# Host layouts in long runs per partition, and scratch of numerators and values by chunk, in a two-layer graph kernel on eight cores

## What was changed

No arithmetic is changed; only where bytes lie in DRAM, the access patterns of the transfers, and the on-chip layout of the numerators that come back. The host hands x, xT and adjT in order chunk, partition, tile or block, column, and the weights in order partition, block, column, so that a partition reads one run of 8 KB where it read runs of 2 KB (x, xT, weight, WT, Wo, and the adjacency, whose strip per partition came as four rows of 512) or of 256 B (Wqs, Wks, Wvs). Three groups of four weight transfers become one transfer each. The scratch of numerators is kept by chunk, partition, head, tile: a store goes from four runs of 256 B per partition to one of 1 KB, a load from four of 2 KB to one of 8 KB. The scratch of values is kept by chunk: a store goes from eight runs of 1032 B per partition to one of 8256 B, and a load per head from one of 8256 B to eight of 1032 B.

```diff
@@ front
-                sp.dma_start(x[c], xT_v[:, :, c * CW:(c + 1) * CW]).then_inc(x_in[c], 16)
+                sp.dma_start(x[c], xT[c]).then_inc(x_in[c], 16)
-            sp.dma_start(wT, WT.rearrange("(k p) n -> p k n", p=P)).then_inc(folded_in, 16)
+            sp.dma_start(wT, WT).then_inc(folded_in, 16)
...
-                pool.dma_start(k.strips[0][:, g * TC:(g + 1) * TC, :], strip_v[:, g, :, 0:CW])...
+                pool.dma_start(k.strips[0][:, g * TC:(g + 1) * TC, :], adjT[0, :, g * TC:(g + 1) * TC, :])...
@@ gat
-                sp.dma_start(k.own_x1, y_v[:, 0:TC, :]).then_inc(own_in, 16)
-                sp.dma_start(k.own_x, x_v[:, 0:TC, :]).then_inc(own_in, 16)
+                sp.dma_start(k.own_nums, scr.y[0]).then_inc(own_in, 16)
+                sp.dma_start(k.own_x1, x[0]).then_inc(own_in, 16)
...
-                for kb in range(KB):
-                    sp.dma_start(k.own_w[:, kb], Wqs[:, kb * P:(kb + 1) * P, :].rearrange("h p f -> p h f")).then_inc(own_w_in, 16)
+                sp.dma_start(k.own_w.rearrange("p k h f -> p k (h f)"), Wqs).then_inc(own_w_in, 16)
...
-                sp.dma_start(y_v[:, c * TC:(c + 1) * TC, h * F:(h + 1) * F], num[:, b]).then_inc(num_out[b], 16)
+                sp.dma_start(scr.y[c, :, h], num[:, b]).then_inc(num_out[b], 16)
...
-                link(nc.vector.tensor_tensor(k.own_x1[:, t, :].rearrange("p (h f) -> p h f", f=F),
-                                             k.own_x1[:, t, :].rearrange("p (h f) -> p h f", f=F),
+                link(nc.vector.tensor_tensor(k.own_nums[:, :, t, :], k.own_nums[:, :, t, :],
                                              own_rden[:, t, :].unsqueeze(2).to_broadcast([P, H, F]), ALU.mult))
@@ project_heads
-        nums = s.sb("nums", [P, 2, TC, D], F32)
+        nums = s.sb("nums", [P, 2, H, TC, F], F32)
...
-                sp.dma_start(nums[:, c % 2], y_v[:, tiles, :]).then_inc(y_in[c % 2], 16)
-                sp.dma_start(xs[:, c % 2], x_v[:, tiles, :]).then_inc(y_in[c % 2], 16)
+                sp.dma_start(nums[:, c % 2], scr.y[c]).then_inc(y_in[c % 2], 16)
+                sp.dma_start(xs[:, c % 2], x[c]).then_inc(y_in[c % 2], 16)
...
-                for kb in range(KB):
-                    sp.dma_start(w[n][:, kb], src[:, kb * P:(kb + 1) * P, :].rearrange("h p f -> p h f")).then_inc(w_in[n], 16)
+                sp.dma_start(w[n].rearrange("p k h f -> p k (h f)"), src).then_inc(w_in[n], 16)
...
-                sp.dma_start(scr.v[:, :, c * TC:(c + 1) * TC, :].rearrange("h p t v -> p h (t v)"),
-                             vv[:, c % 2].rearrange("p h t v -> p h (t v)")).then_inc(v_out[c % 2], 16)
+                sp.dma_start(scr.v[c], vv[:, c % 2]).then_inc(v_out[c % 2], 16)
...
-                    link(nc.vector.tensor_tensor(y[:].rearrange("p t (h f) -> p (t h) f", f=F),
-                                                 nums[:, b].rearrange("p t (h f) -> p (t h) f", f=F),
-                                                 rden[:].rearrange("p t h -> p (t h)").unsqueeze(2).to_broadcast([P, TC * H, F]),
-                                                 ALU.mult))
+                    link(nc.vector.tensor_tensor(y[:].rearrange("p t (h f) -> p h t f", f=F), nums[:, b],
+                                                 rden[:].rearrange("p t h -> p h t").unsqueeze(3).to_broadcast([P, H, TC, F]), ALU.mult))
@@ attend
-                sp.dma_start(v[:, b], scr.v[u]).then_inc(unit_in[b], 16)
+                sp.dma_start(v[:, b].rearrange("p (c t) v -> p c (t v)", t=TC), scr.v[:, :, u].rearrange("c p t v -> p c (t v)")).then_inc(unit_in[b], 16)
...
-        scr.y = dram("y", (N, D), F32)
+        scr.y = dram("y", (C, P, H, TC, F), F32)
...
-        scr.v = dram("v", (H, P, NT, VA), F16)
+        scr.v = dram("v", (C, P, H, TC, VA), F16)
@@ kernel (host)
+            "xT": np.ascontiguousarray(own_x.T.reshape(KB, P, C, CW).transpose(2, 1, 0, 3)),
+            "x": np.ascontiguousarray(own_x.reshape(C, TC, P, D).transpose(0, 2, 1, 3)),
+            "adjT": np.ascontiguousarray(own_adj.T.reshape(NT, P, C, CW).transpose(2, 1, 0, 3)),
```

More of the change, by code:

```diff
@@ L203, in front @@
         block = ctx.enter_context(nc.Block())
-        xT_v = xT.rearrange("(k p) n -> p k n", p=P)
-        strip_v = adjT.rearrange("(g t p) i -> p g t i", p=P, g=C)
         def fewer(c):
@@ L220, in load_x @@
             def load_x(c):
-                sp.dma_start(x[c], xT_v[:, :, c * CW:(c + 1) * CW]).then_inc(x_in[c], 16)
+                sp.dma_start(x[c], xT[c]).then_inc(x_in[c], 16)
             for n, lin_dram in enumerate((lin_iT, lin_jT)):
                 sp.dma_start(lin[:, n, :], lin_dram).then_inc(folded_in, 16)
-            sp.dma_start(wT, WT.rearrange("(k p) n -> p k n", p=P)).then_inc(folded_in, 16)
+            sp.dma_start(wT, WT).then_inc(folded_in, 16)
             load_x(0)
             load_x(1)
-            sp.dma_start(w, weight.rearrange("(k p) n -> p k n", p=P)).then_inc(w_in, 16)
+            sp.dma_start(w, weight).then_inc(w_in, 16)
             for c in range(2, C):
@@ L248, in load_strip @@
             def load_strip(g):
-                pool.dma_start(k.strips[0][:, g * TC:(g + 1) * TC, :], strip_v[:, g, :, 0:CW]).then_inc(first_strip_in if g < 2 else strip_in, 16)
+                pool.dma_start(k.strips[0][:, g * TC:(g + 1) * TC, :], adjT[0, :, g * TC:(g + 1) * TC, :]).then_inc(first_strip_in if g < 2 else strip_in, 16)
             def part_sum(c):
@@ L557, in on_vector @@
             return range(OCT - 3 if n % EXTRA == 0 else OCT - 2, OCT)
-        strip_v = adjT.rearrange("(g t p) i -> p g t i", p=P, g=C)
-        y_v = scr.y.rearrange("(n p) d -> p n d", p=P)
-        x_v = x.rearrange("(n p) d -> p n d", p=P)
         @block.sync
@@ L600, in _ @@
             store_sums(U - 1)
-            sp.wait_ge(own_w_in, 16 * KB)
+            sp.wait_ge(own_w_in, 16)
         @block.scalar
@@ L702, in own_mean @@
                                              k.mean_wh[:, cols].rearrange("p (h f) -> p h f", f=F), ALU.mult))
-                link(nc.vector.tensor_tensor(k.own_x[:, t, cols], k.own_x[:, t, cols],
+                link(nc.vector.tensor_tensor(k.own_x1[:, t, cols], k.own_x1[:, t, cols],
                                              own_base[:].rearrange("p h f -> p (h f)"), ALU.add))
             def own_add(t):
-                ins = nc.vector.tensor_tensor(k.own_x1[:, t, :], k.own_x1[:, t, :], k.own_x[:, t, :], ALU.add)
+                own = k.own_x1[:, t, :].rearrange("p (h f) -> p h f", f=F)
+                ins = nc.vector.tensor_tensor(own, own, k.own_nums[:, :, t, :], ALU.add)
                 link(ins)
@@ L791, in load_strip @@
                     pool.dma_start(k.strips[c % 2][:, g * TC:(g + 1) * TC, :],
-                                   strip_v[:, g, :, c * CW:(c + 1) * CW]).then_inc(strip_in[c % 2][g // 4], 16)
+                                   adjT[c, :, g * TC:(g + 1) * TC, :]).then_inc(strip_in[c % 2][g // 4], 16)
             for c in range(C - 1):
@@ L893, in load @@
             def load(c):
-                tiles = slice(c * TC, (c + 1) * TC)
-                sp.dma_start(nums[:, c % 2], y_v[:, tiles, :]).then_inc(y_in[c % 2], 16)
-                sp.dma_start(xs[:, c % 2], x_v[:, tiles, :]).then_inc(y_in[c % 2], 16)
+                sp.dma_start(nums[:, c % 2], scr.y[c]).then_inc(y_in[c % 2], 16)
+                sp.dma_start(xs[:, c % 2], x[c]).then_inc(y_in[c % 2], 16)
             def load_keys(own_chunk, stop):
@@ L972, in _ @@
                 pool.dma_start(k.rows[:, :, g * CW:(g + 1) * CW], rows_v[:, :, g * CW:(g + 1) * CW]).then_inc(rows_in, 16)
-                pool.dma_start(k.own_strip[:, g * TC:(g + 1) * TC, :], strip_v[:, g, :, 0:CW]).then_inc(strip_in, 16)
+                pool.dma_start(k.own_strip[:, g * TC:(g + 1) * TC, :], adjT[0, :, g * TC:(g + 1) * TC, :]).then_inc(strip_in, 16)
                 if g + 1 < C:
@@ L1201, in raise_weight @@
                 if n != Q:
-                    act.wait_ge(w_in[n], 16 * KB)
+                    act.wait_ge(w_in[n], 16)
                 nc.scalar.activation(wh[:, n].rearrange("p k h f -> p (k h f)"), w[n].rearrange("p k h f -> p (k h f)"), ACT.Copy,
@@ L1333, in _ @@
             load_rest(2)
-            sp.dma_start(wo[:], Wo.rearrange("h f d -> (h f) d").rearrange("(k p) d -> p k d", p=P)).then_inc(wo_in, 16)
+            sp.dma_start(wo[:], Wo).then_inc(wo_in, 16)
             sp.dma_start(xs[:], by_tile(scr.x1)).then_inc(x_in, 16)
@@ L1651, in build @@
         behind = shared[:].rearrange("p t i -> p (t i)").bitcast(F32)
-        k.own_x1, k.own_x = (behind[:, n * TC * D:(n + 1) * TC * D].rearrange("p (t d) -> p t d", t=TC) for n in range(2))
+        k.own_x1 = behind[:, 0:TC * D].rearrange("p (t d) -> p t d", t=TC)
+        k.own_nums = behind[:, TC * D:2 * TC * D].rearrange("p (h t f) -> p h t f", h=H, t=TC)
         k.own_w = behind[:, TC * D:TC * D + KB * D].rearrange("p (k h f) -> p k h f", k=KB, h=H)
```

(15 more changed lines are left out.)

## What the kernel has to compute

```python
def _L0_gnn_ref(x, adj, weight, linear_i, linear_j):
    wh = (x @ weight).reshape(n, NHEADS, OUT_FEATURES)
    awh_i = (wh * linear_i).sum(axis=2)
    awh_j = (wh * linear_j).sum(axis=2)
    e = jax.nn.leaky_relu(awh_i[:, None, :] + awh_j[None, :, :], negative_slope=ALPHA)
    e = e + ((1.0 - adj) * NEG_INF)[:, :, None]
    a = jax.nn.softmax(e, axis=1)
    return jnp.einsum('ijh,jhf->ihf', a, wh).reshape(n, NHEADS * OUT_FEATURES)

def _L1_gnn_ref(node_matrix, adjacency_matrix, Wks, Wqs, Wvs, Wo):
    adj = jnp.maximum(adjacency_matrix, eye)
    q, k, v = (jnp.einsum('nd,hdk->hnk', node_matrix, W) for W in (Wqs, Wks, Wvs))
    scores = jnp.einsum('hqk,hmk->hqm', q, k) * kd ** (-0.5)
    scores = scores + IDENTITY_BIAS * eye - MASK_VAL * (1.0 - adj)
    att = jax.nn.softmax(scores, axis=-1)
    return jnp.einsum('hqm,hmk,hko->qo', att, v, Wo)

x = _layernorm(x + _L0_gnn_ref(x, adj, weight, linear_i, linear_j), axis=-1)
x = _layernorm(x + _L1_gnn_ref(x, adj, Wks, Wqs, Wvs, Wo), axis=-1)
```

## Where the time went without the edit

| | before |
|---|---|
| time, median of 3 runs | 1695.28 us |
| profiled execution: its time, span of its slowest core | 1688.13 us, 1686.1 us |
| busy: TensorE, VectorE, ScalarE, GpSimd | 93%, 88%, 79%, 16% |
| DMA packets, under 512 B, under 2 KB | 140532, 53080, 114144 |
| DMA moved | 127.64 MB |

### One profiled run, no edit

How to read it: one execution, slowest core, us unless ns; L and a number is a source line. 1 busy time by engine, 2 the same in 40 slices (tenths; PEclk the granted TensorE clock), 3 DMA queues, 4 the chain that set the end, 5 groups by cost and what they waited for, 6 DMA issues and landing times. The chain is left out here.

```text
span 1686.1 us, 48216 instructions; the slowest of 8 cores (1665.4 to 1686.1 us)
## 1 busy us (share of the span) xinstructions
PE 1567.2 (93%) x20799; PEld 1257.7 (75%) x20799; DVE 1488.4 (88%) x2284; ACT 1338.9 (79%) x2034; POOL 263.4 (16%) x239
## 2 busy tenths in 40 slices
PE   7997999999999999999999999968889939999996
PEld 2345999999999999999999998843444415555553
DVE  4899999999999999999999999957767758898854
ACT  2486999999999999999999998822222219999995
POOL 5875001001000010010010000014344020100010
PEclk9998999999999999999999999989999969999999
DMA  8343517218118136154172021069999784433300
GB/s 248 37 31 27 57 30 64 43 28 75 33 32 79 30 36 68 29 51 58 31 64 44 27 77 30 15 127 196 192 181 198 146 176 117 91 89 72 72 2 26
DMA packets 140532, 127.64 MB, mean 76 GB/s; under 512 B 53080, under 2 KB 114144, under 8 KB 137888
## 3 DMA queue, kind: packets, MB, share of 16 engines
q1 hardware_dynamic: 96912, 101.48, 25.8%
q0 software_dynamic: 42240, 23.07, 18.6%
q10 hardware_dynamic: 1168, 0.02, 0.1%
HBM read 156.84 MB, written 28.52 MB: 110 GB/s over the span
## 5 line engine op out<-in xcount | busy, mean ns | idle before, releaser
L782 PE MATMUL g_acc<-l_vals,g_neg_rest 128*128 128x130 f16 x6144 | 715.3, 220 | 0.0
L782 PEld LDWEIGHTS g_acc<-l_vals,g_neg_rest 128*128 128x128 fp8e4 x6144 | 586.0, 95 | 0.0
L782 PE MATMUL g_acc<-l_vals,l_first_step 128*128 128x130 f16 x4096 | 481.7, 218 | 12.8 <-DVEq L746 8.7
L782 PE MATMUL g_acc<-l_vals,g_rest 128*128 128x130 f16 x4096 | 478.9, 218 | 3.8 <-DVE g_neg_rest L654 3.8
L615 ACT ACTIVATE g_rest<-l_arow,l_steep 128x512 fp8e5<-128x512 f32 x768 | 477.5, 708 | 5.8 <-PE g_acc L782 4.2
L615 ACT ACTIVATE l_first_step<-l_arow,l_steep 128x512 fp8e5<-128x512 f32 x741 | 462.6, 709 | 11.1 <-PE g_acc L782 10.8
L782 PEld LDWEIGHTS g_acc<-l_vals,l_first_step 128*128 128x128 fp8e4 x4096 | 402.6, 98 | 14.2 <-DVEq L746 9.2
L782 PEld LDWEIGHTS g_acc<-l_vals,g_rest 128*128 128x128 fp8e4 x4096 | 401.2, 98 | 4.8 <-DVE g_neg_rest L654 4.8
L782 PE MATMUL g_acc<-l_vals,l_first_neg 128*128 128x130 f16 x2048 | 245.5, 222 | 0.0
L782 PEld LDWEIGHTS g_acc<-l_vals,l_first_neg 128*128 128x128 fp8e4 x2048 | 196.9, 96 | 0.0
L1542 DVE CUSTOM_DVE_ANT_0 m_junk<-m_rough,n_rows 128x1024 bf16<-128x1024 f32 x111 | 135.8, 1224 | 34.6 <-PE m_rough L1390 33.0
(11 more groups left out here) (251 smaller groups left out, 2295.6 us busy)
## 6 DMA issues: line engine op xcount, KB each, us to landing
l_arow<-scr_a_i SPq DMA_DIRECT2D x64, 256.0 KB, 3.3
scr_v<-p_vv SPq DMA_DIRECT2D x8, 1032.0 KB, 10.6
m_v<-scr_v SPq DMA_DIRECT2D x8, 1032.0 KB, 9.8
k_shared<-adjT POOLq DMA_DIRECT2D x32, 256.0 KB, 16.0
l_strip<-adjT POOLq DMA_DIRECT2D x32, 256.0 KB, 23.2
scr_y<-g_num SPq DMA_DIRECT2D x64, 128.0 KB, 3.2
p_nums<-scr_y SPq DMA_DIRECT2D x7, 1024.0 KB, 15.2
p_xs<-x SPq DMA_DIRECT2D x7, 1024.0 KB, 20.2
```

Source lines behind the costliest of these rows:

```text
L782: mm = pe.matmul(acc[:, b, it, lo:hi], edges[:, t, rows], k.vals[:, OCT * j + t, h, lo:hi], start=j == 0 and t == 0 and lo == 0, stop=j == ...
```

## Measured

The edit cost 1.5% of the run time.

The changed kernel takes 1713.68 us, median of 4 runs, against 1694.35 us for the kernel before in the same comparison: a ratio of 1.015, 95% interval 1.0096 to 1.0204. It is slower, where 1680 us were forecast. Ratios leave out runs that a lower clock on one die had made longer, and where only one run is left (old strips together with the waits) there is none.

The account below looks back on a forecast made before the run. TensorE and VectorE were taken to bound the longest stretch, so the change could act only where transfers gate an engine: 3 + 7 + 5 = 15 us, hence 1680 us, between 1662 and 1695 us.

Parts of the forecast that it names:

- The step that failed: Rest of the projections: DMA near 0.92, key stores delay ScalarE by 10.1 us; relief worth about 5 us of TensorE's idle time.
- Start of the projections, forecast 7 us: Start of the projections: Wks lands about 10 us sooner, partly covered by four query groups, so 7 us gained.
- 7 + 5 = 12 us: Projections: 7 us at their start from earlier Wks, and 5 us of TensorE's idle time in the rest.
- Start of the kernel, forecast 3 us through WT: Kernel start: TensorE's first product waits for WT, landing near 11 us; one 8 KB run brings it some 3 us sooner.
- The first layer, forecast unchanged: Between 130 and 1110 us: no gain, as TensorE and VectorE are busy and shorter transfers there are hidden behind arithmetic.
- The attention stage, forecast zero: Attention: first offset's transfer takes 13.35 us; value loads in 1032 B runs cost more, Wo less; counted zero.
- The way to a slower kernel that I named: Attention: broken-up value loads double the offset's 13.35 us; projections stay bound by VectorE and give nothing; about 1705 us.

## Review

### Why the prediction was wrong

**The main cause.** The change was forecast to gain 15 us and cost about 1.5%. Of the 23 us by which the median span of the cores grew (1675.0 to 1698.1 us), the projections are 17. With earlier transfers, GpSimd's addition of x for the next chunk starts while VectorE normalises the present one, and VectorE then stands still for up to some 4 us at a time. On the core that was slowest before, VectorE's normalising instructions went from 543 to 1014 ns in the mean and the square of the root's reciprocal, on 4 elements per partition, from 161 to 1252 ns. TensorE waits there for that normalised x1: 28.6 us rather than 14.0. The projections went from 233.4 to 250.8 us in the median of the cores; the one core on which next to no normalising work was stretched took 226.4 us. In the three profiled kernels with the new layout of x and without added waits, the twelve cores on which x landed soonest (10.1 to 12.9 us from issue, in the median) took 239.4 to 256.3 us, and the twelve others 222.6 to 243.7 us. Two added waits that only hold GpSimd back brought them to 220.2 us and the changed kernel from a ratio of 1.015 to 1.001, and the new layout of x and numerators alone, put into the old kernel, made it slower by 1.0% (0.2 to 1.9%).

**The step that failed** is the one that counted relief of transfers in the rest of the projections as TensorE's time: "Relief there should be worth about 5 us of TensorE's idle time." The transfers were relieved as forecast; the step missed that a faster transfer lets another engine start, and what that engine collides with. In place of 5 us gained, the projections behind their first chunk's work took 210.2 us rather than 190.7 (medians of the cores, from the first transposition of the second chunk on). The trace before had the warning: GpSimd's addition waited 79.9 us for x in the projections, so it was x's lateness that set where GpSimd's work lay beside VectorE's.

**The collision as a lock.** The Trainium skill, page "SBUF — State Buffer", section "SBUF: two separate sides", says that VectorE and GpSimd share one pair of ports as an exclusive lock held for a whole instruction, which VectorE needs for instructions in a two-port mode or, against a GpSimd instruction that reads SBUF, with two inputs in SBUF: whoever starts first has it, and the other stands still. The trace agrees in its times: beside an addition of 4.5 us on GpSimd one VectorE instruction of 161 ns, which has two such inputs, took as much as 4.1 us on the core that was slowest before, and four of 1.91 us together took 6.09 us, which is the usual time and most of an addition. In which mode those four run no trace here shows.

**Start of the projections, forecast 7 us.** The transfers came as forecast: Wks, the weights of the keys, in 4.9 us, as one transfer rather than four of 12.5 us at the median, and ScalarE's waits for Wks (12.1 us) and for the query stores (7.8 us) fell to nothing and 1.4 us. Most of the gain was lost at once: the first transposition of the second chunk came 40.7 us after the start of the projections rather than 42.3 (medians of the cores). The splitting of the query weights on VectorE took 6.00 us rather than 3.22 beside GpSimd's four products, which took 4.06 us in all rather than 6.14: VectorE now stood behind all four. GpSimd began 0.22 us ahead of VectorE, after an issue of 0.55 us for the strip, where it had begun 0.02 us ahead after an issue of 0.76 us; in the kernel with x and numerators alone, which keeps the long issue, the splitting took 3.22 us again. With GpSimd held back until it was done, it took 2.29 us, and that transposition came after 37.8 us (41.2 in the kernel before with the same waits). With the waits in both kernels all layouts together shorten the projections by 6.4 us; 7 + 5 = 12 us were counted.

**Start of the kernel, forecast 3 us through WT.** The first layer's products began at 148.1 to 150.7 us rather than 150.0 to 152.2, so about 2 us came. They did not come through WT: its first use waited 11.5 us as before on the core that was slowest before. What brought them was not traced.

**The first layer, forecast unchanged.** This missed too. Its products took 962.1 to 967.3 us, not 955.3 to 956.5. TensorE stood idle there for 5.7 to 8.9 us by core in gaps above 0.25 us (0 to 0.7 us before), nearly all while a strip of the adjacency was loading, and each ended 1.2 to 1.6 us after a 16 KB packet of instructions had landed, as though it came late. Strips in the old order brought the gaps to 0 to 2.3 us in one kernel and left 7.8 to 13.0 us in another, so longer strip packets are not shown to be the cause. It stays open, and the stage is longer by 6.8 to 10.9 us by core. Another 2.0 us went between the layer's last product and the first transposition of the projections, 7.7 us rather than 5.7 on every core; they were back at 5.7 to 5.8 us in both kernels with strips in the old order and stayed with the waits alone. Why was not found. The Trainium skill's page "Runtime: NRT & Kernel Launch", section "Instruction fetch mechanics", says that an engine's instructions are refilled in blocks of 16 KiB through a DMA queue of its own; the profile's instruction queue agrees, with 163 packets and 2.67 MB, which is 16 KB each.

**The attention stage, forecast zero.** It took 324.2 to 330.3 us against 325.4 to 332.6, and the first offset took 12.66 us (13.35 before). The value loads in runs of 1032 B took 10.8 us in the median rather than 9.8 on the core that was slowest before, and 8.7 rather than 10.4 on core 0. The way to a slower kernel that I named, value loads in short runs that double the time of that offset's transfer, did not happen.

**What is still open** beside the first layer's gaps: some executions of the changed kernel's variants had TensorE's granted clock at 0.81, neither of its two levels (1.2 and 2.4 GHz are 0.5 and 1.0), on some cores from 61 to 220 us, and those cores began the first layer about 13 us later. The profiled execution of the change (1709.02 us) and one more run (1706.52 us) have none of it by their clocks, 0.966 to 0.976 by core; the two others (1718.35 and 1731.55 us) have cores at 0.950 to 0.958 over the span, so some of the measured 1.5% may be this: the two runs without it are 0.7 and 0.9% above the median before. Why it comes was not found. In the projections TensorE's mean granted clock by core was 0.90 to 0.94 after and 0.93 to 0.95 before; how much of the 17.4 us is products at a lower clock, and not the wait itself, was not separated.

### What to carry to other kernels

A wait for a transfer on an engine off the critical path may be what keeps that engine's work away from another's: before a transfer is made faster, look up in the timeline what starts when it lands and what runs beside it. When VectorE and GpSimd both work on one stage, compare the mean of equal VectorE instructions before and after; a mean that doubles on the same shape is a sign of a collision, and a wait that fixes the order of the two engines can be worth more than the transfer. A stage median over all cores, with the core that escaped as control, told this cause better than the slowest core alone: there the normalising instructions kept their mean, and others were stretched.

### What the runs showed that I had not expected

- A VectorE instruction on 128 partitions of 4 elements took up to 4.1 us beside a GpSimd addition of 4.5 us; the usual time is 161 ns.
- The same change moved the median projections of the profiled executions by 17.4 us up or by 6.4 us down, depending on whether GpSimd was held back behind VectorE.
- 0.2 us more or less between the starts of GpSimd and VectorE went with 3.22 or 6.00 us for the same VectorE instruction, alike on all eight cores.
- TensorE's gaps that fit no wait moved between 0 and 13 us per core from one kernel to the next, and were alike on the cores of one within some 5 us: 0 to 0.7 us before, 5.7 to 8.9 after, 0 to 2.3 with old strips, 7.8 to 13.0 with old strips and the waits.
